# An adaLN block with mixture-of-experts on eight cores: the shared expert in quarters of its width instead of halves of the tokens

**Profile.** One profiled execution on the slowest core, in us unless ns is written; L12 is line 12 of the kernel. 1 busy time (PEld: TensorE's weight loads), 2 busy tenths in 40 slices (PEclk: granted clock), 3 DMA queues, 4 the chain that ended last, 5 costly groups with the idle time before them and its releaser, 6 DMA issues.

```text
span 4961.9 us, 55193 instructions; the slowest of 8 cores (4879.5 to 4961.9 us)
## 1 busy us (share of the span) xinstructions
PE 4277.6 (86%) x21622; PEld 2028.5 (41%) x21622; DVE 847.4 (17%) x1397; ACT 596.0 (12%) x1082; POOL 851.5 (17%) x1046
## 2 busy tenths in 40 slices
PE   2699998999999788789898987888899799989864
PEld 1244443445445445444343433433443344444321
DVE  3332222264500000000000000000000000002333
ACT  1100000023101111010001101101111101100000
POOL 1011000000132222210022221222222222223000
PEclk7699999999999999999999998999999899999987
DMA  9566553474357888884476776677777533337866
GB/s 191 104 106 106 97 95 67 87 222 143 73 96 133 142 143 151 153 163 83 84 127 116 144 143 124 118 144 142 123 142 135 106 52 64 57 56 160 169 151 163
DMA packets 206043, 604.81 MB, mean 122 GB/s; under 512 B 37472, under 2 KB 63840, under 8 KB 199392
## 3 DMA queue, kind: packets, MB, share of 16 engines
q0 software_dynamic: 146464, 469.41, 54.8%
q1 hardware_dynamic: 59328, 131.87, 8.3%
HBM read 1061.98 MB, written 72.91 MB: 229 GB/s over the span
## 4 chain that ended last, share of the span: by engine, by line
PE 72%; DMA 21%; issue 3%; DVE 2%; ACT 1%; POOL 0%; SPq 0%; DVEq 0%; POOLq 0%; ACTq 0%
PE ps L568 23%; PE ps L509 13%; PE ps L596 13%; PE ps L606 9%; PE ps L620 7%; DMA OUT<-ra 7%; DMA wring<-SHGU 5%; DMA wring<-DWB,gab 4%; PE ps L521 4%; DMA wring<-GUP,gab 2%; DMA wring<-WMOD 1%; DMA ra<-WO 1%; DMA wring<-SHD 1%; PE ps L475 1%; PE ps L585 1%
## 5 line engine op out<-in xcount | busy, mean ns | idle before, releaser
L568 PE MATMUL ps<-rb,wring 128*128 128x512 f16 x5632 | 1251.7, 384 | 65.6 <-DMA wring<-SHGU 65.5
L596 PE MATMUL ps<-rb,wring 128*128 128x512 f16 (+2 forms) x5280 | 849.7, 322 | 73.4 <-DMA wring<-GUP,gab 73.2
L568 PEld LDWEIGHTS ps<-rb,wring 128*128 128x128 f16 x5632 | 553.8, 99 | 746.7 <-issue 108.2
L620 PE MATMUL ps<-wring,ra 128*128 128x512 f16 x2816 | 630.4, 387 | 115.4 <-DVE s L1077 48.4
L509 PE MATMUL ps<-ra,wring 128*128 128x512 f16 x3072 | 675.6, 382 | 17.8 <-DMA wring<-WQKV 14.4
L606 PE MATMUL ps<-wring,s 128*128 128x512 f16 x1892 | 480.9, 419 | 221.1 <-DMA wring<-DWB,gab 220.6
L596 PEld LDWEIGHTS ps<-rb,wring 128*128 128x128 f16 x5280 | 474.8, 99 | 450.0 <-issue 99.0
L1154 POOL DMA_INDIRECT wring<-GUP,gab x330 | 330.6, 1002 | 988.7 <-PE ps L568 398.8
L620 PEld LDWEIGHTS ps<-wring,ra 128*128 128x128 f16 x2816 | 279.1, 99 | 466.4 <-issue 149.3
L509 PEld LDWEIGHTS ps<-ra,wring 128*128 128x128 f16 x3072 | 301.1, 98 | 389.3 <-issue 33.6
L1028 DVE TENSOR_TENSOR ra<-ra,ps 128x512 f16<-128x512 f16 x176 | 120.6, 688 | 1831.2 <-PE ps L568 1819.7
(11 more groups left out here) (141 smaller groups left out, 1461.7 us busy)
## 6 DMA issues: line engine op xcount, KB each, us to landing
wring<-SHGU POOLq DMA_DIRECT2D x176, 512.0 KB, 7.1
wring<-SHD POOLq DMA_DIRECT2D x88, 512.0 KB, 7.2
ra<-WMOD POOLq DMA_DIRECT2D x64, 512.0 KB, 16.3
wring<-WQKV POOLq DMA_DIRECT2D x48, 512.0 KB, 10.3
Y<-ra SPq DMA_DIRECT2D x172, 128.0 KB, 1.9
wring<-WMOD POOLq DMA_DIRECT2D x32, 512.0 KB, 13.5
rb<-X SPq DMA_DIRECT2D x16, 1024.0 KB, 10.0
ra<-X SPq DMA_DIRECT2D x16, 1024.0 KB, 6.3
```

What stands on the lines that cost most here:

```text
L568: m = pe.matmul(bank((w, c, i, h)), slot3(n, KC, 128)[:, k, :], h2[0][:, k, h * 512:(h + 1) * 512], start=(k == 0), stop=(k == KC - 1))
L596: m = pe.matmul(bank((w, s, i))[:, 0:wd], slot3(n, KC, 128)[:, k, :], xg[:, k, 0:wd], start=(k == 0), stop=(k == KC - 1))
L620: m = pe.matmul(bank(("d", c, pn, t)), hid[:, k, t * 128:(t + 1) * 128], slot(n)[:, kk * 512:(kk + 1) * 512], start=(k == 0), stop=(k == I ...
```

**Starting point.**

- time, median of 3 runs: 5038.8 us (4937.73 to 5639.17)
- the profiled execution: 4963.22 us, span of its slowest core 4961.9 us
- busy share of the span: TensorE 86%, VectorE 17%, GpSimd 17%, ScalarE 12%
- bytes moved: 604.81 MB, mean 122 GB/s
- shared gate/up matmuls (L568): from 1197.7 to 4504.4 us
- shared down matmuls (L620), the last one: begins at 4913.7 us
- from issue to landing, median: wring<-SHGU 7.1 us, wring<-SHD 7.2 us, wring<-GUP 7.0 us, OUT<-ra 4.6 us
- VectorE in the last stage, mean of one: L1041 750 ns, L1045 2352 ns, L1064 1225 ns (each 128x2048)

**Computes.**

```python
h = layernorm(x) * (1 + ca) + sa
kvt = cumsum((h @ Wk.T) * (h @ Wv.T), axis=tokens) * denom
x = x + ga * (((h @ Wq.T) * kvt) @ Wo.T)
h = layernorm(x) * (1 + cb) + sb
shared = (silu(h @ sh_gate.T) * (h @ sh_up.T)) @ sh_down.T          # width 5632
probs = softmax(h @ router.T); two largest, made to sum to 1 -> combine
out = sum_e combine[:, e] * ((silu(h @ gate_e.T) * (h @ up_e.T)) @ down_e.T)   # width 1408
x = x + gb * (out + sigmoid(h @ shared_gate.T) * shared)
```

**Modification.** The shared expert goes over all 2048 tokens in four quarters of its width, 11 of the 44 blocks of 128 each. A weight of gate/up is loaded once and used for 64 matmuls instead of twice for 32. The down projection of a quarter gives part sums: quarter 0 stores them in SH, quarters 1 and 2 load them, add and store them again, quarter 3 goes to the output. Its weights lie in one buffer of their own, `dw`, filled by three DMAs after the down projection before has finished. The weight ring has seven slots in the feed-forward part. The 15 slots run in order of size, largest first, spread by their number of loads over quarter 0's down projection and all of quarters 1 and 2. VectorE instead of ScalarE takes the gathered, transposed tiles out of PSUM. Beside the gate/up steps of quarter 3, the base X1 + gb * (experts + part sums) is formed for all tokens and stored back to X1; the last projection then only multiplies, adds the base and stores, through 14 buffers.

```diff
+RING_ATT = 5
+RING_FFN = 7
+NYST = 6
+NPREV = 4
+NFB = 14
...
+def gate_or_up(q, n):
+    return ("G", q, n // 2, "gu"[n % 2], (0, 1, 2, 3))
...
+    shared = []
+    for q in range(NQ - 1):
+        if q:
+            shared += [gate_or_up(q, n) for n in range(2 * IM)]
+        shared += [("D", q, pn) for pn in range(4)]
+    p += spread(slots, lambda x: {"SG": 2.0, "SD": 2.75}.get(x[0], 0.0),
+                shared, lambda x: {"G": 64.0, "D": 176.0}[x[0]])
+    for n in range(2 * IM):
+        p += [gate_or_up(3, n)]
+        if 2 <= n < 18:
+            p += [("B", n - 2)]
+    p += [("D", 3, pn) for pn in range(4)]
     return p
...
+def spread(a, cost, b, time):
+
+    suma, sumb = sum(map(cost, a)), sum(map(time, b))
+    out, ia, done, at = [], 0, 0.0, 0.0
+    for x in b:
+        while ia < len(a) and done * sumb <= at * suma:
+            done += cost(a[ia])
+            out.append(a[ia])
+            ia += 1
+        out.append(x)
+        at += time(x)
+    return out + a[ia:]
...
-        def shared_down(c, pn):
-            pe.wait_ge(sem["hid_ok"], 88 * (c + 1))
-            for kg in range(11):
-                n = wait_load(("d", c, pn, kg))
-                for kk in range(4):
-                    k = 4 * kg + kk
-                    for t in range(8):
...
+        def shared_down(q, pn):
+            pe.wait_ge(sem["hid_ok"], 4 * IM * (q + 1))
+            pe.wait_ge(sem["dw_in"], 48 * (4 * q + pn + 1))
+            for t in range(NT):
+                wait_bank(("d", q, pn, t))
+                for k in range(IM):
+                    m = pe.matmul(bank(("d", q, pn, t)), hid[:, k, t * 128:(t + 1) * 128],
+                                  dw[:, k, :], start=(k == 0), stop=(k == IM - 1))
+                m.then_inc(sem["group_done"], 1)
...
+        def base(t):
+            dve.wait_ge(yg_in[t % 2], 32 * (t // 2 + 1))
+            dve.tensor_scalar(ya[t % 2], ya[t % 2], w1[:, t:t + 1], None,
+                              op0=ALU.mult).then_inc(sem["r_ok"], 1)
+            dve.wait_ge(sem["r_ok"], 2 * t + 1)
+            dve.scalar_tensor_tensor(yb[t % 2], yb[t % 2], w2[:, t:t + 1], ya[t % 2],
+                                     op0=ALU.mult, op1=ALU.add).then_inc(sem["r_ok"], 1)
...
+            for h in range(2):
...
+                dve.tensor_mul(gated, sht[t % 2][:, cols], gb16[:, cols]).then_inc(
+                    sem["gated_ok"], 1)
...
+                dve.tensor_tensor(x1h[n % 2], x1h[n % 2], gated, op=ALU.add).then_inc(
+                    sem["base_ok"], 1)
...
+        def down_load(q, pn):
+            if q or pn:
+                gp.wait_ge(sem["group_done"], done(("d", q - (pn == 0), (pn - 1) % 4, NT - 1)))
+            for k0, k1 in ((0, 4), (4, 8), (8, IM)):
+                gp.dma_start(dw[:, k0:k1, :], SHD[q, pn][:, k0:k1, :]).then_inc(
+                    sem["dw_in"], 16)
...
         def f_load(e):
             t, pn = fin[e]
...
+            if e >= NFB:
+                sp.wait_ge(fb_sent[e % NFB], 16 * (e // NFB))
+            sp.dma_start(fbuf[e % NFB],
                          X1[t * 128:(t + 1) * 128, pn * 512:(pn + 1) * 512]).then_inc(
+                             fb_in[e % NFB], 16)
...
+        ahead = NFB - 2
+        for e in range(ahead):
             f_load(e)
+        for e in range(len(fin)):
+            if e + ahead < len(fin):
+                f_load(e + ahead)
+            f_store(e)
```

More of the change, by code:

```diff
@@ L88, in program @@
     for n in range(32):
[L89 to L99, removed]
-        for i in range(IM):
[L101 to L128, removed]
-    return p
-def finals():
[L134 to L139, removed]
+        extra.setdefault(10 + n // 8, []).append(("SC", n))
@@ new lines, in program @@
+    extra[14] = [("TOKLD",)]
+    first = order[0]
+    extra[16] = [("GA", first, t) for t in range(2)]
+    extra[18] = [("TS", first, 0)]
+    extra[19] = [("TS", first, 1)] + [("GA", first, t) for t in range(2, SIZES[first])]
+    extra[21] = [("TS", first, t) for t in range(2, SIZES[first])]
+    p += [("G", 0, 0, "g", (0, 1, 2)), ("T2", 7), ("G", 0, 0, "g", (3,))]
+    for n in range(1, 2 * IM):
+        p += [gate_or_up(0, n)] + extra.get(n, [])
+    slots = []
+    for n, s in enumerate(order):
+        nxt = order[n + 1] if n + 1 < NSL else None
+        more = [("TS", nxt, t) for t in range(SIZES[nxt])] if nxt is not None else []
+        for i in range(IM):
+            slots += [("SG", s, i)]
+            if i == 1 and nxt is not None:
+                slots += [("GA", nxt, t) for t in range(min(2, SIZES[nxt]))]
+        for pn in range(4):
+            if pn < len(more):
+                if pn >= 2:
+                    slots += [("GA", nxt, pn)]
+                slots += [more[pn]]
+            slots += [("SD", s, pn)]
@@ L142 @@
+def finals():
+    return [(t, pn) for pn in range(4) for t in range(NT)]
 class Plan:
@@ L151, in __init__ @@
         self.g, self.freed, self.load, self.used, self.source = {}, [], {}, [], []
+        self.place, self.turn, self.before = [], [], []
+        self.last_in, self.ring, self.next = {}, RING_ATT, 0
         self.count = {}
         self.y = {}
+        self.sd_order = []
         self.wused = 0
-        self.slotno, self.ts_seen = {}, 0
+        self.slotno, self.tileno = {}, {}
         for st in prog:
@@ L193, in __init__ @@
                 self.last = len(self.freed)
+            elif kind == "FFN":
+                self.ring, self.next = RING_FFN, 0
             elif kind == "G":
[L195 to L199, removed]
-            elif kind == "TS":
[L201 to L206, removed]
+                q, i, w, cs = st[1:]
+                for c in cs:
+                    self.group((w, q, i, c), "sil_ok" if w == "g" else "hid_ok")
+                if 0 in cs:
+                    self.weights((w, q, i), ("SHGU", 2 * (q * IM + i) + (w == "u")),
+                                 "group_done", self.last)
+                else:
+                    self.used[self.load[w, q, i]] = ("group_done", self.last)
+            elif kind == "TS":
+                s, t = st[1:]
+                if t == 0:
+                    self.slotno[s] = len(self.slotno)
+                self.tileno[s, t] = len(self.tileno)
+                for b in range(2):
+                    self.group(("ts", s, t, b), "ts_ok", 8)
             elif kind == "SG":
@@ L219, in __init__ @@
             elif kind == "D":
-                c, pn = st[1:]
-                for t in range(8):
[L222 to L226, removed]
-                for kg in range(11):
[L228 to L231, removed]
+                q, pn = st[1:]
+                for t in range(NT):
+                    if q < 3:
+                        self.y["d", q, pn, t] = len(self.y)
+                    self.group(("d", q, pn, t), ("y_ok", "yd_ok", "yd_ok", "ftmp_ok")[q])
     def group(self, key, sem, by=1):
@@ L243, in weights @@
     def weights(self, key, source, sem, value):
-        self.load[key] = len(self.used)
+        n = self.load[key] = len(self.used)
+        slot = self.next % self.ring
+        self.next += 1
+        self.place.append(slot)
+        self.before.append(self.last_in.get(slot))
+        self.turn.append(1 if self.before[n] is None else self.turn[self.before[n]] + 1)
+        self.last_in[slot] = n
         self.used.append((sem, value))
@@ L334, in _build @@
[L334 to L355, removed]
+    hid = carve(ra, 0, F16, IM, 2048)
+    xg = carve(ra, 45056, F16, KC, 512)
+    stag = [carve(ra, 61440 + 4096 * i, F16, 2048) for i in range(2)]
@@ new lines, in _build @@
+    hids = carve(ra, 69632, F16, IM, 512)
+    yst = [carve(ra, 80896 + 1024 * i, F16, 512) for i in range(NYST)]
+    sgt = [carve(ra, 87040 + 1024 * i, F16, 512) for i in range(4)]
+    ssgt = [carve(ra, 91136 + 1024 * i, F16, 512) for i in range(2)]
+    dw = carve(ra, 93184, F16, IM, 512)
+    prev = [carve(s1, 1024 * i, F16, 512) for i in range(NPREV)]
+    rt = ra[:, 69632:80896]
+    lgt = carve(rt, 0, F32, NT, 9)
+    rA = carve(rt, 1024, F32, NT, 8)
+    rM1 = carve(rt, 1536, F32, NT, 8)
@@ new lines, in _build @@
+    rM2 = carve(rt, 2048, F32, NT, 8)
+    rL2 = carve(rt, 2560, F32, NT, 8)
+    rMh = carve(rt, 3072, F16, NT, 8)
+    rT = carve(rt, 3584, F32, 8, NT)
+    rP = carve(rt, 4096, F32, 8, NT)
+    rC = carve(rt, 4608, F32, NT, 8)
+    rpos = carve(rt, 5120, F32, NT, 8)
+    rG = carve(rt, 5632, F32, NT, 8)
+    v16 = [carve(rt, 6144 + 64 * i, F32, NT) for i in range(6)]
+    v8 = [carve(rt, 6656 + 32 * i, F32, 8) for i in range(8)]
+    v8i = carve(rt, 7168, I32, 8)
+    v1 = [carve(rt, 7232 + 4 * i, F32, 1) for i in range(2)]
@@ L357, in _build @@
+    exs = carve(rt, 7296, F32, NSL)
+    hi = carve(rt, 7424, I32, 2, NT)
+    lo = carve(rt, 7552, I32, 2, NT)
+    smask = carve(rt, 7680, F32, 128)
     idg = carve(gab, 0, I32, NSL, 22)
@@ L573, in slot_tr, with gate_up @@
-        def slot_tr(s):
-            nt = SIZES[s]
-            kpb = 8 // nt
```

(192 more changed lines are left out.)

367 lines of the change are left out of this document (125 added, 242 removed).

**Outcome.** The kernel now needs 6.5% less time.

The changed kernel takes 4621.07 us in the median (4613.05 to 5266.95), against 4990.85 us for the kernel before in the same comparison. The ratio is 0.9353, 95% interval 0.9321 to 0.9384: 6.5% faster, some 320 us. (Some executions, of either kernel, have one die at a lower clock and take longer; the ratios, and the times given for the experiments, leave them out.) The profiled execution took 4626.41 us, the span of its slowest core is 4625.4 us.

What follows compares the result with a forecast made beforehand. The prediction took TensorE, with holes from weights, to bound the feed-forward parts after about 1200 us. Its sum was 4963 - 250 - 60 - 90 + 20 = 4583 us, stated as 4600 us for disturbed cores, in 4490 to 4790.

Steps and rivals of the forecast that it cites:

- TensorE is the limit there: Feed-forward parts after about 1200 us: TensorE limits, four large matmul groups need about 3050 us, with holes from weights.
- An expert down projection holds three of five slots: Expert down projections: three ring slots come free together, so the next one's third load issues late; 220.6 us of waits.
- Loading shared weights once, and spreading the experts evenly: Feed-forward loads: with a seven-slot ring, these let two expert projections fit the ring; no size of their own.
- About 100 of 353 us of weight waits survive, -250 us: Waits ahead of expert down, expert gate/up and shared gate/up: about 100 of 353 us stay, mostly in two-tile experts; -250 us.
- Pace, -60 us: Expert down matmuls: 1892 were busy 480.9 us where 0.216 us each gives 409 us; about -60 us.
- The last stage, -90 us: Last stage: two output stores in flight instead of one, less three reloads of some 12 us and some 10 us at the end.
- Forming the base may lag, +20 us: Beside gate/up steps of 13.8 us: about 10 us of VectorE per tile, and the store-then-load chain may lag; +20 us.
- The way to slower: In-order load queue blocks on down-projection loads and gathers: about +420 us on the sum, 5020 us; chance of slower 0.04.
- the two largest terms: The -250 us for waits ahead of expert and shared gate/up weights, and the -90 us for the last stage.

**Why the prediction was right.**

The forecast was 4600 us in 4490 to 4790; the kernel takes 4621 us. The main cause is the one it put first: **the weight ring grew from five slots to seven, so that the next expert down projection's three weights can be loaded while one runs.** With the ring put back at five and everything else changed, the kernel took 4926.6 us, 0.9969 of the time before, so those two slots are worth 305 us of some 320. The rest of the change comes out at about nothing, but not because it does nothing: on one core, the last stage runs 57 us over its matmuls' need with five slots, where it ran 151 us over in the kernel before, and the other stretches lose 84 us.

1. *TensorE is the limit there, and its holes are weights that land too late.* Right. The matmul count is the same, TensorE's busy share went from 86% to 92%, and on the slowest cores its wait ahead of the expert down projections went from 220.6 to 21.2 us (13.4 to 34.5 us on the other seven).

2. *An expert down projection holds three of five slots, which come free together, so the third load of the next is issued only then.* Right, and shown twice. With five slots the trace has that load issued after 10 to 14 us of standstill on GpSimd and TensorE waiting 5.3 us for it. With five slots and the weights freed one at a time, this wait fell from 215.2 to 7.1 us (36.6 us with the wait ahead of the second weight) and the kernel took 4730 us instead of 4927. The unit to double is what one step holds at once: a sixth slot, which makes it two times three, gave 218 of the 305 us. The Trainium skill's page "Trainium Kernel Development and Optimization", section "Best Practices", asks for double buffers so that DMA and compute overlap. This case agrees, with the 218 us of the sixth slot.

3. *Loading shared weights once, and spreading the experts evenly, were named beside the ring as reasons why two projections fit.* These two do not carry it. With each shared gate/up weight loaded twice again the kernel took 4678 us, 57 us more (one run). With the experts packed as before it took 4565 to 4591 us, some 40 us less; why was not followed up. Working in quarters of the width matters more through the room it makes: a quarter's hidden values take 44 KB of each partition instead of 88 KB, and the changed kernel's two slots more take 8 KB.

4. *About 100 of 353 us of weight waits survive, -250 us.* For the same three kinds of wait over the same part of the kernel, 60 us are left: 21.2 us ahead of expert down, 9.1 us ahead of expert gate/up and 29.8 us ahead of shared gate/up, which makes -293 us. TensorE's other idle time in that part, which was not forecast, grew from some 21 to 61 us: 19.4 us for the shared down weights, 30 us with nothing in the profile that it waits for, 11 us for VectorE. The two errors cancel.

5. *Pace, -60 us.* Measured: the 1892 expert down matmuls are busy for 430.1 us instead of 480.9 us, -51 us, and all of TensorE's matmuls together for 42 us less. Holes and pace go together: with five slots, after a wait of 5.31 us, the granted clock was at half, which is 1.2 GHz, in the first 4.4 us, and 44 matmuls took 12.59 us instead of 9.66 us.

6. *The last stage, -90 us.* Measured from the last shared gate/up matmul: 153 us over the matmuls' need before, 60 us after, -93 us, of which 87 us are idle time of TensorE. The parts were a little different: the three reloads of the single weight buffer cost 47.3 us, 16 us each, not 36 us, and after the last matmul only some 4 us follow instead of 10. How much of it is two stores in flight and how much the earlier base was not taken apart by a run.

7. *Forming the base may lag, +20 us.* Mis-sized: about +40 us. The steps beside it take 343 us for matmuls that need 304 us; 22.1 us are waits for shared gate/up weights (part of the 29.8 us above), the rest pace. VectorE's work is not the limit (busy for 173 of the 343 us). The store of half a tile of X1 and the load into the same buffer behind it, mostly 10 to 12 us each, hold up the base, and the base holds up the gathers that stand ahead of the weight loads in GpSimd's queue.

8. *The way to slower: the load queue blocks, so that 16 shared down projections wait some 20 us each and a base tile takes 20 us instead of 13.8, +420 us.* It came in small. The 16 shared down projections waited 66.7 us for their weights in all, in 8 waits, 47.3 us of it in the last quarter; and in the middle of the last quarter two base tiles took some 35 us, not 40.

The sum in the prediction takes 380 us off the time of the profile before. Measured between the two profiles it is 337 us: 293 us of the three waits and 42 us of pace, 87 us of idle time in the last stage, less 41 us of other waits and less 44 us between 1200 and 1560 us, most of them in a stretch of some 40 us around 1400 us in which TensorE hardly gets on (below). The forecast lacked this stretch, and it is about all that the sum missed; that the errors in the other terms cancel to about 1 us is luck. The chances, 0.88 for faster, rested on the two largest terms, which were both read from waits in the trace with their cause visible there.

A limit of the runs: the 305 us hold for five against seven slots within the changed kernel. Neither more slots nor the earlier release of the weights, which takes no memory, was tried in the kernel before, so how much of the gain it could have had without the quarters stays open.

**What to carry to other kernels.**

Count how many ring slots one step holds until it ends. If the ring is not twice that, a step right behind another can end in a wait for a load that could not be issued: here 37 of the 60 expert down projections waited, 220.6 us in all. The fix is a slot more or an earlier release, whichever is cheaper: here one slot gave 218 us and freeing the weights one by one gave 197 us with no slot at all. A new cut of the work that saves loads should be read for the memory that it sets free as well: in this one the halved loads were worth about 57 us and the two slots 305 us.

**What the runs showed of the hardware.**

*A burst of small scatters and a TensorE that trickles.* The changed kernel issues its 32 scatters of token numbers in 40 us (1361.4 to 1401.4 us on the slowest core), the kernel before in 81 us (1353.9 to 1435.1 us). In the changed kernel, TensorE then executes one matmul every 2.5 to 4.2 us, with nothing in the profile that it waits for. Windows of that core (start and end, length, then busy time and count of TensorE, its weight loads, VectorE, ScalarE and GpSimd, granted clock, DMA share, GB/s), and TensorE's own rows:

```profile
1340.00:1375.00 35.00, 34.04 (x158) 15.28 (x156) 16.61 (x64) 3.58 (x6) 10.94 (x12) 1.00 0.08 10
1375.00:1419.00 44.00, 8.27 (x15) 1.55 (x16) 0.00 (x0) 0.00 (x0) 25.34 (x29) 0.52 0.48 89
1419.00:1460.00 41.00, 41.00 (x185) 18.27 (x186) 5.50 (x8) 3.47 (x6) 1.65 (x3) 0.97 0.24 39
```

```profile
1380.82 0.59 PE L598 MATMUL ps<-rb,wring 128*128 128x512 f16 x1 [2.94 <-issue]
1383.34 0.59 PE L598 MATMUL ps<-rb,wring 128*128 128x512 f16 x1 [1.93 <-issue]
...
1385.89 0.58 PE L598 MATMUL ps<-rb,wring 128*128 128x512 f16 x1 [1.96 <-issue]
```

15 matmuls in 44 us, where 204 would run: about 41 us lost. It is seen on the four cores of one die (26.8 to 36.7 us of such gaps) and on none of the other in that execution, and on none of the eight cores of the kernel before. In the six kernels of the experiments the burst takes 40 to 49 us, and in each profiled execution three or four cores of one die show the gaps too (2.5 to 34.4 us), those of the other die none. The cause was not tested. The Trainium skill's page "Runtime: NRT & Kernel Launch", section "Instruction fetch mechanics", says that an engine's sequencer fetches its instructions through a DMA queue of its own, mostly hidden; no run here shows whether that fetch was held up by the scatters.

*The clock follows the holes.* With five slots, around the wait of 5.31 us (the columns are those above, core 5):

```profile
1762.60:1767.00 4.40, 4.36 (x11) 1.59 (x12) 0.00 (x0) 0.00 (x0) 0.00 (x0) 0.50 1.09 235
1767.00:1775.00 8.00, 8.00 (x35) 3.42 (x34) 0.00 (x0) 1.76 (x3) 0.00 (x0) 0.90 0.28 76
```

The granted clock is 0.50 after the wait, 11 matmuls in 4.4 us, and 0.90 over the next 8 us; in the changed kernel, two such projections without a wait have 1.00. The Trainium skill's page "Trainium Architecture — The Big Picture", section "What this means for kernel authors", says that TensorE runs at 1.2 or 2.4 GHz depending on recent activity. The trace agrees, with 0.50 behind the wait and 1.00 without one. A hole of 5.31 us thus cost 8.2 us, with the 2.9 us that the matmuls behind it took longer.
